# One-hot patterns of a graph kernel's adjacency build, laid out tile by tile, with node fields stored twice

**Trace summary.** How to read it: one execution, slowest core, us unless ns; L and a number is a source line. 1 busy time by engine, 2 the same in 40 slices (tenths; PEclk the granted TensorE clock), 3 DMA queues, 4 the chain that set the end, 5 groups by cost and what they waited for, 6 DMA issues and landing times.

```text
span 2454.0 us, 60944 instructions
## 1 busy us (share of the span) xinstructions
PE 2303.9 (94%) x22294; PEld 1879.1 (77%) x22294; DVE 1467.4 (60%) x3013; ACT 1465.1 (60%) x2373; POOL 979.8 (40%) x958
## 2 busy tenths in 40 slices
PE   2899999979998899879899999999999999999997
PEld 2678777769998899853477777777777777777776
DVE  8899988871113200174666666666666666666663
ACT  0799777760000200023588878888787878878884
POOL 2110101000000000000377777777777777777770
PEclk9899999989997899955699999999999999999997
DMA  4344444459993799706411211111111111111111
GB/s 106 136 183 180 190 172 174 177 211 359 358 357 125 290 352 361 280 22 265 150 50 48 50 49 49 49 49 49 49 50 49 49 49 49 49 49 49 49 49 33
DMA packets 75047, 332.27 MB, mean 135 GB/s; under 512 B 26506, under 2 KB 28042, under 8 KB 62314
## 3 DMA queue, kind: packets, MB, share of 16 engines
q1 hardware_dynamic: 41694, 267.34, 28.4%
q0 software_dynamic: 30240, 61.99, 10.0%
q10 hardware_dynamic: 3036, 1.93, 0.4%
HBM read 223.61 MB, written 107.57 MB: 135 GB/s over the span
## 4 chain that ended last, share of the span: by engine, by line
PE 50%; DVE 0%; ACT 0%; issue 0%; DVEq 0%; ACTq 0%
PE pair_bank L1432 21%; PE general_turn_relation L1445 10%; PE unit_bank L1445 9%; PE window L1459 5%; PE general_acc_relation L1470 3%; PE window L1453 1%; PE window L1501 0%; PE unit_bank L1501 0%; DVE general_sums_relation L1380 0%; DVE general_hot_relation L1340 0%; DVE tile_base L1340 0%; DVE src_index L1337 0%; ACT pair_fields L1250 0%; DVE s L1407 0%; DVE s L1409 0%
## 5 line engine op out<-in xcount | busy, mean ns | idle before, releaser
L1315 POOL DMA_INDIRECT gathered_rows<-relation_rows,row_index x896 | 925.3, 1033 | 1038.1 <-issue 1038.1
L1432 PE MATMUL pair_bank<-general_hot_relation,src_index 128*128 128x392 bf16 x1824 | 473.5, 342 | 10.9 <-DVE general_hot_relation L1340 10.1
L863 PE MATMUL sums<-parts,a_in 128*128 128x193 bf16 x4802 | 428.1, 250 | 36.3 <-DMA a_in<-adjacency 20.2
L863 PEld LDWEIGHTS sums<-parts,a_in 128*128 128x128 bf16 x4802 | 418.0, 142 | 46.5 <-DMA a_in<-adjacency 19.7
L1250 ACT CAST pair_fields<-pair_bank 128x784 f16<-128x784 f32 x456 | 337.7, 816 | 146.4 <-PE pair_bank L1432 146.4
L1250 ACT CAST s<-pair_bank 128x784 f16<-128x784 f32 x456 | 337.6, 816 | 75.2 <-PE pair_bank L1432 75.2
L593 ACT CAST a_buf<-pair 128x784 bf16<-128x784 f32 x392 | 319.0, 814 | 85.1 <-PE pair L553 80.0
L553 PE MATMUL pair<-key_hot_buf,low_hot_buf 128*128 128x98 bf16 x3136 | 349.2, 269 | 5.3 <-DVE key_hot_buf L500 5.3
L1250 ACT CAST unit_a<-pair_bank 128x784 f16<-128x784 f32 x456 | 332.1, 816 | 0.0
L553 PEld LDWEIGHTS pair<-key_hot_buf,low_hot_buf 128*128 128x128 bf16 x3136 | 291.7, 116 | 51.4 <-DVE key_hot_buf L500 10.0
L1340 DVE TENSOR_SCALAR general_hot_relation<-iota_pair,pair_keys 128x784 bf16<-128x784 f16 x912 | 325.4, 419 | 0.0
(11 more groups left out here) (208 smaller groups left out, 2857.4 us busy)
## 6 DMA issues: line engine op xcount, KB each, us to landing
a_in<-adjacency SPq DMA_DIRECT2D x98, 1568.0 KB, 8.6
adjacency<-a_buf SPq DMA_DIRECT2D x98, 784.0 KB, 3.3
relation_rows<-tab SPq DMA_DIRECT2D x7, 2048.0 KB, 6.6
gathered_rows<-relation_rows,row_index POOLq DMA_INDIRECT x896
relation_rows<-tab SPq DMA_DIRECT2D x7, 1536.0 KB, 5.3
edge_fields<-edge_field SPq DMA_DIRECT2D x1, 1568.0 KB, 6.9
out<-s SPq DMA_DIRECT2D x1, 1536.0 KB
pair_fields<-edge_fields,pair_row POOLq DMA_INDIRECT x49, 2.6
```

The lines of the kernel that those rows point to most:

```text
L863: mm = t.matmul(bank[u][:, 0:cols], a_in[:, u, k::z.NB], m.parts[:, k, :], start=(k == 0), stop=(k == z.NB - 1))
L1315: g.indirect_dma_start(rows[:, k, j, :], None, table, bass.IndirectOffsetOnAxis(ap=m.row_index[:, at:at + 1], axis=0)).then_inc(rows_in[k] ...
L1432: mm = t.matmul(pair_bank[n % 2][:, c, 0:z.KEYS], low[:, n // BATCH % DEPTH, :, n % BATCH], keys[n // BATCH % DEPTH][:, n % BATCH, c * z.K ...
```

**Timings so far.**

| what | before |
|---|---|
| time, median of 3 | 2453.97 us (2452.09 to 2459.03) |
| profiled execution | 2456.13 us, span 2454.0 us |
| busy in the build stage, 73 to 530 us (457 us) | PE 454.3, PEld 362.4, DVE 411.2, ACT 373.2, POOL 35.9 us |
| granted TensorE clock, same stretch | 0.99 of full |
| L553 pair products, 3136 | 349.2 us busy; idle before 5.3 us, all on DVE |
| L500 low-field compares, 196 | 240.2 us, 1226 ns each; idle before 48.4 us, 36.1 of it on the pair products |
| L500 key compares, 196 | 189.8 us, 969 ns each; no idle before |
| L593 PSUM copies, 392 | 319.0 us, 814 ns each; idle before 85.1 us, 80.0 of it on the pair products |
| L579, L580 placing of fields | 211 and 229 ns each |

**Computes.**

```python
def _ngcf_conv(x, W1, W2, src, dst, n_nodes):
    deg_out = jnp.clip(segment_sum(ones, src), 1.0)
    deg_in = jnp.clip(segment_sum(ones, dst), 1.0)
    norm = rsqrt(deg_out[src] * deg_in[dst])
    msg = (x[src] @ W1 + x[src] * x[dst] @ W2) * norm[:, None]
    return x @ W1 + segment_sum(msg, dst)
def _L1_gnn_ref(features, weight_r, src, dst, etype):
    hw = einsum('nd,rdf->rnf', features, weight_r)
    M = segment_sum(hw[etype, src] / deg[dst][:, None], dst)
    updated = relu(0.2 * features + 0.8 * M)
    return where((deg > 0)[:, None], updated, features)
h = relu(layernorm(x)); x = x + conv2(relu(conv1(h)))
h = relu(layernorm(x)); return x + _L1_gnn_ref(h, ...)
```

**Modification.** The patterns of one tile are now contiguous (tile outermost, columns innermost). To compare, VectorE reads a pattern of 0 to 127 (`iota16`, bf16) in runs of two and the field from a new ring of four blocks, `fields_twice`, in which each value stands twice in a row. ScalarE writes that ring from PSUM; the tensor that held the keys is gone, and `pair_low` is kept only for the blocks that the relation stage needs, by one further copy for these blocks. TensorE's products read step 1 on both sides.

```diff
+    g.iota(m.iota16[:, :], pattern=[[1, P]], base=0, channel_multiplier=0, **small)
...
+RING = 4
...
-        low = sb("low_hot_buf", [P, 2, TILES // RUN, P, RUN], BF16)
-        keys = sb("key_hot_buf", [P, 2, TILES // RUN, z.PCOLS, RUN], BF16)
+        low = sb("low_hot_buf", [P, 2, TILES, P], BF16)
+        keys = sb("key_hot_buf", [P, 2, TILES, z.PCOLS], BF16)
+        twice = sb("fields_twice", [P, RING, 2, z.PB, 2], BF16)
...
-                        at = slice(TILES * n, TILES * (n + 1))
-                        for k, (hot, field, cols) in enumerate(((low, m.pair_low, P), (keys, m.build_key, z.PCOLS))):
-                            shape = [P, TILES // RUN, cols, RUN]
-                            ins = v.tensor_tensor(hot[:, n % 2, :, :, :], bcast(m.iota_low[:, 0:cols, :], 1, shape),
-                                                  bcast(field[:, at].rearrange("p (c j) -> p c j", j=RUN), 2, shape),
+                        b, q = divmod(n, block_batches)
+                        for k, (hot, cols) in enumerate(((low, P), (keys, z.PCOLS))):
+                            shape = [P, TILES, cols // 2, 2]
+                            ins = v.tensor_tensor(hot[:, n % 2, :, :].rearrange("p j (w t) -> p j w t", t=2),
+                                                  bcast(m.iota16[:, 0:cols].rearrange("p (w t) -> p w t", t=2), 1, shape),
+                                                  bcast(twice[:, b % RING, k, TILES * q:TILES * (q + 1), :], 2, shape),
                                                   ALU.is_equal)
...
-                            mm = t.matmul(bank[g % 2][:, p // 4, col:col + z.PCOLS], low[:, k, j // RUN, :, j % RUN], keys[:, k, j // RUN, :, j % RUN],
+                            mm = t.matmul(bank[g % 2][:, p // 4, col:col + z.PCOLS], low[:, k, j, :], keys[:, k, j, :],
...
-                        at = slice(b * z.PB, (b + 1) * z.PB)
-                        a.copy(m.pair_low[:, at], turn[b % 2][:, 0:z.PB])
-                        ins = a.copy(m.build_key[:, at], turn[b % 2][:, z.PB:2 * z.PB])
+                        for k in range(2):
+                            ins = a.copy(twice[:, b % RING, k, :, :],
+                                         bcast(turn[b % 2][:, k * z.PB:(k + 1) * z.PB], 2, [P, z.PB, 2]))
                         if b >= z.PAIR_BLOCK:
                             at = slice((b - z.PAIR_BLOCK) * z.PB, (b - z.PAIR_BLOCK + 1) * z.PB)
+                            a.copy(m.pair_low[:, at], turn[b % 2][:, 0:z.PB])
                             ins = a.copy(m.pair_key[:, at], turn[b % 2][:, 2 * z.PB:3 * z.PB])
...
-                                        bcast(m.pair_low[:, bass.ds(at + z.PAIR_BLOCK * z.PB, BATCH)], 1, [P, P, BATCH]), ALU.is_equal)
+                                        bcast(m.pair_low[:, bass.ds(at, BATCH)], 1, [P, P, BATCH]), ALU.is_equal)
```

**Predicted.** Prediction: TensorE bounds the 457 us build stage before, VectorE after; VectorE's 396 us plus handover losses make some 412 us, 45 us less, so the kernel takes 2410 us, range 2396 to 2450.

**After the run.** New time over old: 0.983, so faster.

The changed kernel takes 2413.9 us (2410.33 to 2415.39, 4 runs) against 2454.87 us (2452.09 to 2459.03, 4 runs) measured beside it: ratio 0.983, 95% interval 0.9811 to 0.9849, 41 us less. The profiled execution took 2415.28 us, its span is 2413.3 us at a mean granted clock of 0.939.

What follows compares the result with a forecast made beforehand.

Steps and rivals of the forecast that it cites:

- TensorE sets the pace before, and the step costs it: Build stage: TensorE busy 454 of 457 us; a step-4 pair product costs 0.087 us, more than a contiguous one of 128 columns.
- A contiguous product at 0.06 us: Build stage, TensorE: pair product falls from 0.087 to 0.06 us, a group from 1.06 to 0.84 us, 392 groups 329 us.
- The compares in runs of two stay as fast: Build stage, VectorE: compares keep their pace, a batch stays at 2.02 us unheld.
- The strongest rival: Build stage: runs of two slow compares, batch about 3.8 us, stage 745, kernel about 2740; slower by over 0.3%: 0.12.
- VectorE's 396 us and some 16 us of handover then set the stage: Build stage: 196 VectorE batches take 396 us; with handover losses between three engines, some 412 us in place of 457.
- still below: Build stage: ScalarE's 373 us plus some 12 us stays below VectorE's pace.
- The added placing: Build stage, ScalarE: wider placing and one more copy in the later blocks add some 12 us, an estimate.

**Why the prediction was right.**

The prediction said 2410 us (2396 to 2450), and the kernel takes 2413.9, 41 us less than before where 45 were forecast.

The main cause is shown: TensorE read the moving operand of the pair products (the side that the product itself reads, not the one that a weight load brings in; here the key patterns, 98 columns of bf16) with a step of four elements, and that made a product take 0.0875 us instead of 0.0475. With the moving operand alone put back to step 4 the kernel took 2456.7 us (before: 2454.5 beside it) and a product 0.0875 us; with the stationary operand alone put back it took 2412.4 us and a product 0.0475 us. 3136 products at 0.04 us are 125 us of TensorE time, and 41 of them came out, because VectorE's compares (396 us without a pause) and a loop of ScalarE and TensorE then hold the stage.

- *TensorE sets the pace before, and the step costs it.* Right. That was read from a group of eight pair and two degree products, 1.06 us with no wait in it, against products in another stage that read step 1 and were cheaper per column. The prediction did not say which of the two operands paid; it is the moving one alone. The stationary load grew from 98 to 114 ns with the step, and that stayed hidden.
- *A contiguous product at 0.06 us.* Too dear: 0.0475 us measured, a group about 0.71 us of TensorE's time instead of 0.84. The prediction split a period of another stage by columns and then took the price of a product of 128 columns for one of 98; the same split gives 0.72 x 98 / 1552 = 0.045 us, close to what was measured. The error cost nothing, since other engines bind after the change.
- *The compares in runs of two stay as fast.* Right: 1222 and 971 ns against 1226 and 969. The strongest rival, a kernel of 2740 us, needed them to take almost twice as long. The Trainium skill ("Vector Engine (DVE) Microarchitecture Reference", 5.1) asks of a two-source compare for this pace only 2-byte types, an innermost step of one and more than one element in the innermost run; a run of two satisfies that, and the trace agrees with 1222 ns for 2048 elements.
- *VectorE's 396 us and some 16 us of handover then set the stage.* Near in size, 416 us from 73 us on, but the 16 us were put down without rows for them, so that they came so near is in part luck. It is also only half of the story: the prediction called ScalarE, with 373 us before and some 12 added, "still below". The added placing was rightly sized (the copies that write each field twice take 273 ns each, the extra ones 244: 98 x 273 + 22 x 244 = 32 us, before 49 x (211 + 229) = 22, so about 10 us more), and ScalarE's busy time is even 361 us in the shorter stage. What was missed is that ScalarE's copies and TensorE's products form a loop: TensorE adds copy g-1 into the degrees before it starts the pair products of group g+1, and copy g+1 waits for those, so a copy often waits for products that waited for an earlier copy. With VectorE relieved that loop still held the stage for 406 us. The runs show the tie: 46 us of compares taken away gave 11 us, half of each copy taken away (317.7 - 194.9 = 123 us of ScalarE's busy time) gave 3 us, both together gave 46 us.

The Trainium skill ("SBUF — State Buffer", section "Door 1: The DMA port swizzle (why `[64,N]` ≈ `[32,N]`)") says that accesses run at full bandwidth while at least two fall into the same 16-byte line; a step of four bf16 elements still puts two into each line and would be free by that rule. For TensorE's moving operand page and measurement differ, and the measurement decides: 0.0875 us with this step, 0.0475 without. For the stationary operand the Trainium skill ("TensorE: Matmul & The Clock Gate", section "Weight-path perf modes — Fast Weight Load (FWL) and DoubleRow") lists the read of a fast weight load as packed or strided. No run here shows whether these loads are of that kind; with that operand alone at step 4 a load took 114 ns in place of 98, and the kernel's time stayed.

**What to carry to other kernels.**

Lay the moving operand of short products out contiguously first: here 98 columns of bf16 cost 0.0875 us with a step of four and 0.0475 without. A step in the stationary operand can stay if its load hides behind the columns, as it did here. Ask, before counting a gain, where the next engine's unheld cadence lies and which handover loop runs through the others: here 125 us of TensorE time were worth 41. When relieving one engine gives little and relieving another gives little, relieve both in one run before concluding that neither matters.

**What the runs showed of the hardware that was not expected.**

**A product with the step takes almost the same time at both levels of TensorE's clock.** At the start of the stage the granted clock is 0.50 in both kernels (the lower level, 1.2 GHz); TensorE had stood still for 4.92 us (before) and 5.15 us (after) ahead of its first pair products at 73.6 us. From 80 to 90 us, when it is in full work, the clock is 1.00 (2.4 GHz). A window of each kernel (us; PE, PEld, DVE, ACT, POOL, then granted clock, DMA share, GB/s) and its timeline there, kernel before and kernel after:

```profile
76.00:78.00 2.00, 2.00 (x18) 1.60 (x17) 1.60 (x2) 1.56 (x5) 0.00 (x0) 0.50 0.03 8
...
76.04 0.92 PE L553 MATMUL pair<-key_hot_buf,low_hot_buf 128*128 128x98 bf16 x8
...
76.78 0.83 PE L538 MATMUL degree<-a_buf,ident 128*128 128x392 bf16 x2
```

```profile
75.90:78.00 2.10, 2.10 (x20) 1.67 (x19) 1.70 (x2) 1.65 (x5) 0.00 (x0) 0.50 0.04 8
...
75.98 0.86 PE L557 MATMUL pair<-key_hot_buf,low_hot_buf 128*128 128x98 bf16 x8
...
76.64 0.85 PE L542 MATMUL degree<-a_buf,ident 128*128 128x392 bf16 x2
```

With step 4 a product takes 0.74 / 8 = 0.0925 us at the lower level and 0.0875 at the higher; contiguous, 0.66 / 8 = 0.0825 and 0.0475. The step thus adds 0.01 us at the lower level and 0.04 at the higher. So the read with a step seems bound by something that does not go with TensorE's clock, about 0.9 ns per column; what it is was not tried.

**Some GpSimd gathers took far longer beside VectorE's compares.** Before, a gather of fields took 0.905 us (median, at most 1.48); after, 1.83 us, with one of 6.87 and one of 18.96. With ScalarE's copies halved, two lasted 65.43 us and one 31.08. The first of these, VectorE's busy time beside it (us; DVE, granted clock, DMA share, GB/s), what TensorE then waited for, and VectorE's next compare:

```profile
88.32 65.43 POOL L408 DMA_INDIRECT pair_fields<-edge_fields,pair_row  x1 [6.17 <-PE general_turn_deg L536]
```

```profile
88.00:152.00 64.00, 64.00 (x65) 1.00 0.49 198
```

```profile
155.38 0.29 PE L533 MATMUL general_turn_deg<-ident,pair_fields 64*128 64x64 bf16 x2 [3.51 <-DMA pair_fields<-edge_fields,pair_row]
...
156.76 1.23 DVE L503 TENSOR_TENSOR low_hot_buf<-iota,fields_twice 128x2048 bf16<-128x2048 bf16 x1 [3.79 <-PE pair L557]
```

VectorE's compares stopped at 152.97 us, for the first time since the gather began, and the gather ended at 153.75. The stop came from the late gather itself: gathers run eight blocks ahead, TensorE had used up the fields, and VectorE waited 3.79 us for it. TensorE waited 6.9 us for such fields in that run, so a part of what ScalarE's relief should have given was lost there; the changed kernel shows no such wait. That the compares hold the gather fits these rows, but no edit tested it, and it isn't the whole rule: the gather of 18.96 us ended without a pause of VectorE above 0.03 us, and others beside compares without a pause took 0.9 to 1.9 us. The Trainium skill ("SBUF — State Buffer", "🎯 Summary: rules for kernel authors") says that of VectorE with two SBUF inputs and a GpSimd operation that reads SBUF the later one blocks until the first is done; the trace agrees in direction, and if that is the cause here, one hold outlasted some 64 compares.
